# Attention products cut into tiles of 64 rows, paired over two PSUM banks

## The chip, the cores and the metric

One core of a Trainium2 chip runs the whole program in one launch. Its engines are TensorE (PE, with its weight loads as PEld), VectorE (DVE), ScalarE (ACT), GpSimd (POOL) and the DMA engines, whose transfers SyncE (SP) issues. The metric is the device time of one run in microseconds.

## The reference

Three blocks, each added to `x` (32 sequences of 64 tokens, 256 channels). Only the first is touched by the change.

```python
x = x + xattn(layernorm(x), ctx_768, Wq, Wkv, Wproj, bproj)   # 16 heads of 64, 1601 keys of width 192
x = x + state_space(layernorm(x), ...)                          # scan over 64 tokens
x = x + experts(layernorm(x), ...)                              # gated mixture of 8

def xattn(x, y, Wq, Wkv, Wproj, bproj):
    q = heads(x @ Wq);  k, v = heads(y @ Wkv)
    a = softmax(q @ k.T * 64 ** -0.5)
    return merge(a @ v) @ Wproj + bproj
```

## The kernel before

Keys and values are never formed. The query is taken through the key weights (`Q`, 192 wide for each head), so that scores are products of `Q` with the context itself (`yT`, 192 x 1601), and the output is the probabilities times the context (`yN`), which then goes through the value weights. Every fp32 operand stands as two fp16 halves, a high one and the remainder (`hi`, `lo`), and three or four products replace one.

The work is cut into 16 pairs of sequences (`p`) and 16 tiles for each pair (`t` from 0 to 15; `G = 16 p + t`, 256 in all). A tile is 128 rows: 2 heads of 64 tokens of one sequence. For each tile:

- TensorE makes the scores (`score`, lines 624 and 629) in PSUM banks 0 to 3: a remainder product of 64 rows for each of four key chunks, then four products of 128 rows for each.
- VectorE takes two maxima over 801 and 800 keys (`maximum`, line 940) and makes the bias `nb` (line 942). ScalarE makes the exponentials of all 1601 keys in one instruction (line 807).
- VectorE casts them to the high half (`high`, 949), GpSimd subtracts for the low half (`probs_low`, 566), and DMAs turn both (`hT`, `lT`).
- Two tiles later (`BEHIND = 2`) TensorE multiplies them with the context (`gather`, lines 643 to 647) into PSUM bank 6. ScalarE and VectorE normalise (825, 959), ScalarE makes the output's high half (831) and VectorE its low half (`o_low`, 965 and 966, from PSUM). A DMA turns the output (`OT`).

Beside that, each pair needs products for the next or the last pair, put into fixed tiles: the query (`q_half`, 595, tiles 1 and 2), the query through the key weights (`qk_group`, 605, one group of two heads in each of tiles 3 and 5 to 11), the values (`values`, 661, tiles 0 and 4) and the projection (`project`, 672, tiles 1 and 5). This document calls them visits. Each is made by TensorE behind the tile's `gather`, in PSUM bank 7 (the projection in bank 4). ScalarE and VectorE take the result out of PSUM at the end of the same turn of their own loops (for a `qk_group`: `qk_high`, 798, then `qk_low`, 932), and only then may TensorE write the bank again (semaphore `qk_lo`, one count for each group).

All instructions are written out in program order, engine by engine, with semaphores between engines. Nothing is scheduled by a planner: an engine that waits holds up all that stands behind it. GpSimd also cuts one piece of the next context in each tile (`cut`, lines 531 to 554).

```python
for G in range(NT + BEHIND + 5):          # TensorE, lines 722 to 781
    score(G); gather(G - BEHIND)
    ...                                   # the visit of this tile
    pe.wait_ge(qk_lo, HP * (p + 1) + i - 2)
    qk_group(i - 2)
```

## Time and profile before

| | us |
|---|---|
| median of 3 runs (lowest, highest) | 2496.41 (2494.96, 2497.78) |
| the profiled execution | 2493.68 |
| its span, first to last instruction | 2491.8 |
| granted TensorE clock over the span | 0.990 of full speed |
| busy in the span: PE, DVE, ACT, POOL | 2384.9, 1736.6, 1202.7, 1797.6 |

Times inside the program are counted from the first instruction of the profiled execution. A row of the timeline gives the start, the time from the first start to the last end of merged instructions of one line, the engine, the line, the result and operands, and the count. The recorded length of a matmul holds its way through the array, so that matmuls overlap in the record: how long one keeps the next waiting is read from the starts. Tile 0 of the scores starts at 23.1 us and the last at 1853.9 us.

### The profile page before, as it was taken

Reading aid. Unit: us, or ns where it says so; the run is one execution under the profiler, and the core shown is the slowest. Engines: PE = TensorE matmul, PEld = TensorE weight load, DVE = VectorE, ACT = ScalarE, POOL = GpSimd, SP = SyncE. Lnnn points to the kernel's source line nnn. Section 1 sums busy time; section 2 is a strip of 40 time slices with the busy share of each in tenths; the row PEclk is TensorE's granted clock in tenths of the full one; section 3 lists DMA queues with packets and bytes.
Section 4 is the critical chain, followed back from the end, with each engine's and each line's share of the span. In section 5 each row is a group of like instructions: output and inputs, shape, how many; then the busy total and the mean of one; then the engine's idle time right before and its main releaser. Section 6 shows DMA issues by size and latency. Waiting matters only on the chain. (4 is left out here: it accounts for less than half of the span.)

```text
span 2491.8 us, 60918 instructions
## 1 busy us (share of the span) xinstructions
PE 2384.9 (96%) x24180; PEld 1491.5 (60%) x24180; DVE 1736.6 (70%) x3171; ACT 1202.7 (48%) x2510; POOL 1797.6 (72%) x1403
## 2 busy tenths in 40 slices
PE   6999999999999999999999999999998788889998
PEld 3666666666666666666666666666654322256665
DVE  7766666666666666667666666666666899976766
ACT  3444344444434443444444344434335698836765
POOL 6788787878787787878787877878861398855551
PEclk8999999999999999999999999999999899999999
DMA  8888988989897988889898988989993300048885
GB/s 218 166 175 179 180 183 177 183 171 190 171 194 169 179 178 181 184 180 180 174 182 173 193 173 177 182 176 185 186 177 92 73 1 1 1 88 137 136 132 92
DMA packets 1148187, 384.32 MB, mean 154 GB/s; under 512 B 1070272, under 2 KB 1122128, under 8 KB 1147776
## 3 DMA queue, kind: packets, MB, share of 16 engines
q1 hardware_dynamic: 1147904, 380.43, 77.4%
q8 instruction: 191, 3.13, 0.5%
q14 instruction: 92, 0.75, 0.1%
HBM read 111.86 MB, written 4.19 MB: 47 GB/s over the span
## 5 line engine op out<-in xcount | busy, mean ns | idle before, releaser
L643 PE MATMUL psum<-yN,hT 128*128 128x384 f16 x3072 | 775.0, 326 | 4.2 <-DMA lT<-xT 2.9
L644 PE MATMUL psum<-yN,lT 128*128 128x192 f16 x3072 | 753.8, 246 | 0.0
L629 PE MATMUL psum<-yT,Q 128*128 128x512 f16 (+2 forms) x4096 | 745.7, 334 | 0.0
L629 PEld LDWEIGHTS psum<-yT,Q 128*128 128x128 f16 x4096 | 377.6, 97 | 375.6 <-issue 88.7
L566 POOL TENSOR_TENSOR xT<-xT 128x1601 f16<-128x1601 f32 x128 | 413.8, 3233 | 192.7 <-DVE xT L949 159.8
L940 DVE TENSOR_REDUCE mx<-psum 128x1 f32<-128x801 f32 (+1 forms) x512 | 498.5, 987 | 64.5 <-PE psum L629 57.6
L566 POOL TENSOR_TENSOR pl<-prob,ph 128x1601 f16<-128x1601 f32 x128 | 413.9, 3234 | 176.6 <-DVE ph L949 93.6
L807 ACT ACTIVATE prob<-psum,nb 128x1601 f32<-128x1601 f32 x128 | 204.5, 1597 | 505.1 <-DVE nb L942 505.1
L807 ACT ACTIVATE xT<-psum,nb 128x1601 f32<-128x1601 f32 x128 | 204.5, 1597 | 486.3 <-DVE nb L942 486.3
L643 PEld LDWEIGHTS psum<-yN,hT 128*128 128x128 f16 x3072 | 300.8, 98 | 196.2 <-issue 5.1
L949 DVE CAST xT<-xT 128x1601 f16<-128x1601 f32 x128 | 160.8, 1256 | 220.9 <-ACT xT L807 220.9
L644 PEld LDWEIGHTS psum<-yN,lT 128*128 128x128 f16 x3072 | 300.9, 98 | 6.3
L949 DVE CAST ph<-prob 128x1601 f16<-128x1601 f32 x128 | 148.5, 1160 | 221.0 <-ACT prob L807 221.0
L2064 DVE COPY W<-psum 128x1024 f32<-128x1024 f32 (+1 forms) x128 | 141.4, 1105 | 63.3 <-PE psum L1920 63.1
L1611 ACT ACTIVATE h<-hs,dec 128x512 f32<-128x512 f32 x252 | 164.0, 714 | 26.5 <-POOL hs L1665 26.3
L1665 POOL TENSOR_SCALAR hs<-h 128x512 f32<-128x512 f32 x256 | 154.5, 614 | 29.4 <-DVE h L1565 12.0
L1568 DVE SCALAR_TENSOR_TENSOR h<-psum,Bb,h 128x512 f32<-128x512 f32 x252 | 169.9, 743 | 2.9 <-ACT h L1611 2.2
L2029 ACT ACTIVATE W<-psum 128x1024 f32<-128x1024 f32 x128 | 131.1, 1025 | 79.3 <-PE psum L1920 79.3
L547 POOL TENSOR_TENSOR yN<-stage,yN 128x768 f16<-128x768 f32 x96 | 158.1, 1647 | 7.7
L624 PE MATMUL psum<-yT,Q 64*128 64x512 f16 (+2 forms) x1024 | 132.6, 337 | 9.6 <-ACT prob L807 8.1
L959 DVE SCALAR_TENSOR_TENSOR psum<-psum,rden,Olo 128x192 f32<-128x192 f32 x256 | 108.9, 426 | 32.2 <-ACT Olo L825 5.4
L825 ACT ACTIVATE Olo<-psum,rden 128x192 f32<-128x192 f32 x256 | 107.2, 419 | 8.4 <-PE psum L647 8.4
(212 smaller groups left out, 3363.2 us busy)
## 6 DMA issues: line engine op xcount, KB each, us to landing
stage<-in_ctxN SPq DMA_DIRECT2D x96, 384.0 KB
wnat<-in_WF SPq DMA_DIRECT2D x30, 512.0 KB, 5.1
stage<-in_ctxT SPq DMA_DIRECT2D x32, 400.5 KB
stage<-in_ctxT SPq DMA_DIRECT2D x32, 400.0 KB
stage<-in_ctxT SPq DMA_DIRECT2D x32, 200.2 KB
...
OT<-Oh SPq DMA_TRANSPOSE x256, 2.8
...
```

The source lines that it names most:

```text
L547: pool.tensor_tensor(N_[:, m:m + 4, CTX:], v, N_[:, m:m + 4, 0:CTX], ALU.subtract).then_inc(piece_cut, 1)
L566: pool.tensor_tensor(pl[G % 2][:, 0:J], prob[G % 2], ph[G % 2][:, 0:J], ALU.subtract).then_inc(lo_kept, 1)
L629: ins = pe.matmul(psS[:, lo:hi], Q[p % 2][:, q, b, tt * P:(tt + 1) * P], yT[b][:, y, lo:hi], start=False, stop=(n == 3))
L643: pe.matmul(psO[:, 0:2 * CTX], hT[G % 2][:, n, :], yN[b][:, n, :], start=(n == 0), stop=False)
L644: pe.matmul(psO[:, 0:CTX], lT[G % 2][:, n, :], yN[b][:, n, 0:CTX], start=False, stop=False)
L807: act.activation(prob[G % 2], psS, ACT.Exp, bias=nb[:, G % 2:G % 2 + 1], scale=SCALE, accum_out=den[:, G % 4:G % 4 + 1]).then_inc(expd, 1)
L940: dve.tensor_reduce(mx[:, m + n:m + n + 1], psS[:, lo:hi], AX_X, ALU.max).then_inc(maxed, 1)
L949: dve.tensor_copy(ph[G % 2][:, 0:J], prob[G % 2]).then_inc(hi_kept, 1)
L1568: dve.scalar_tensor_tensor(h2[g][:, :], psU[g], Bb[:, g, t:t + 1], h1[g][:, :], ALU.mult, ALU.add).then_inc(h2_done, 1)
L1611: act.activation(h1[g][:, :], hs[g][(t + 1) % 2][:, :], ACT.Copy, scale=dec[:, g, t:t + 1]).then_inc(h1_done, 1)
L1665: pool.tensor_scalar(hs[g][t % 2][:, :], h2[g][:, :], 100.0, -100.0, ALU.min, ALU.max).then_inc(clipped, 1)
L2064: dve.tensor_copy(mixed_out(n, 1, part), mixed_in(n, 1, part)).then_inc(kept_far, 1)
```

## The change

- **Tiles of 64 rows.** Each product of 128 rows in scores, `gather`, query, query through key weights, values and projection becomes two products of 64 rows (`LOWER`, `UPPER`) that write two different PSUM banks and stand side by side. What needs both halves of the rows in one bank is done in two turns (`FIRST`, `SECOND`), with a semaphore `laid` that TensorE raises and waits for itself. The scores use four chunks of about 400 keys. `gather` writes banks 4 and 5, which VectorE adds when it normalises, in SBUF (`On`).
- **Visits over two banks.** One visit now fills banks 6 and 7 (`psW`). There are seven for a pair: the query in tile 0, two groups of `qk` in each of tiles 2, 7, 8 and 9, the values in tile 3, the projection in tile 5 (in pair 0 the query in tile 6, `qk` in tiles 8 to 11). Their first turn stands ahead of the tile's `gather`, the second behind it. A product with the zero half of the key weights is left out. ScalarE and VectorE empty the banks in the next turn of their loops (`evicted`): ScalarE ahead of that tile's exponentials, VectorE behind that tile's maxima.
- **Exponentials in two halves**, each with its own sum and its own count of `expd`.
- **The output's low half by GpSimd** (`out_low`), from SBUF, ahead of `probs_low`, in place of VectorE's `o_low`.
- The cuts and loads of the remainder rows of the context take two blocks of 400 or 401 keys each; their sizes stay.

The diff's core:

```diff
-        def steps(p):
-            return (1, 2, 3, 5, 6, 7, 8, 9, 10, 11) if p else (4, 5, 6, 7, 8, 9, 10, 11, 13, 14)
+        def visit(G):
+            p, t = divmod(G, 16)
+            if p and t == 3:
+                return "values", p - 1, 0
+            if p and t == (5 if p < NPAIR else 4):
+                return "project", p - 1, 0
+            if p % 2 == 0 and p + 2 < NPAIR and t == 12:
+                return "rows", p // 2 + 1, 0
+            if p + 1 < NPAIR:
+                tiles = (0, 2, 7, 8, 9) if p else (6, 8, 9, 10, 11)
+                if t == tiles[0]:
+                    return "q", p + 1, 0
+                if t in tiles:
+                    return "qk", p + 1, tiles.index(t) - 1
+            return "", 0, 0
+        def evicted(G):
+            return G - 1 if G <= NT else G
...
+            def out_low(G):
+                o = Oh[G % 2]
+                pool.wait_ge(o_hi, G + 1)
+                pool.tensor_tensor(o[:, CTX:2 * P], On[G % 2][:, P:CTX], o[:, P:CTX], ALU.subtract)
+                pool.tensor_tensor(o[:, 2 * P:], On[G % 2][:, 0:P], o[:, 0:P], ALU.subtract).then_inc(o_kept, 1)
...
                     factor(ln2, 1, slice(0, NPAIR - 1))
+                if G > BEHIND:
+                    out_low(G - BEHIND - 1)
                 probs_low(G)
...
+            FIRST, SECOND = ((0, LOWER), (1, UPPER)), ((0, UPPER), (1, LOWER))
...
+            def qk_two(m, turn):
+                for c in range(2):
+                    for own, w in ((True, 0), (True, 1), (False, 0)):
+                        for i, rows in (FIRST, SECOND)[turn]:
+                            g, h2 = 2 * m + i, int((rows == UPPER) == own)
+                            ins = pe.matmul(psW[i][:, (2 * c + h2) * P:(2 * c + h2 + 1) * P], WkD[rows, w, g, h2, c * P:(c + 1) * P],
+                                            qT[rows, g, h2, :], start=(turn == c == w == 0 and own),
+                                            stop=(turn == 1 and c == 1 and not own))
+                return ins
...
-                if G:
-                    pe.wait_ge(expd, G)
-
-                for c in (0, 3, 1, 2):
-                    lo, hi = CHUNKS[c]
-                    rows = slice(0, C1) if c < 2 else slice(C1, P)
-                    pe.matmul(psS[:, lo:hi], Q[p % 2][rows, 3, b, tt * P:(tt + 1) * P], yT[b][rows, 1, lo:hi],
-                              start=True, stop=False)
-                for c in range(4):
-                    lo, hi = CHUNKS[c]
-                    for n, (q, y) in enumerate([(0, 0), (1, 1), (0, 2), (2, 0)]):
-                        ins = pe.matmul(psS[:, lo:hi], Q[p % 2][:, q, b, tt * P:(tt + 1) * P],
-                                        yT[b][:, y, lo:hi], start=False, stop=(n == 3))
-                    if c in (1, 3):
-                        ins.then_inc(scored, 1)
+                def product(c, rows, q, y, start, stop):
+                    lo, hi = KEYS[c]
...
+                met = []
+                for half in range(2):
+                    if G:
+                        pe.wait_ge(expd, 2 * (G - 1) + half + 1)
+                    even, odd = 2 * half, 2 * half + 1
+                    product(even, LOWER, 3, 1, True, False)
+                    product(odd, UPPER, 3, 1, True, False)
+                    for q, y in ((0, 0), (1, 1), (0, 2), (2, 0)):
+                        product(even, LOWER, q, y, False, False)
+                        ins = product(odd, UPPER, q, y, False, False)
+                    met.append(first_laid(ins))
+                for half in range(2):
+                    pe.wait_ge(laid, met[half])
+                    even, odd = 2 * half, 2 * half + 1
+                    for n, (q, y) in enumerate(((2, 0), (0, 0), (0, 2), (1, 1))):
+                        product(even, UPPER, q, y, False, n == 3)
+                        ins = product(odd, LOWER, q, y, False, n == 3)
+                    ins.then_inc(scored, 1)
...
+                h, l = hT[G % 2], lT[G % 2]
                 for n in range(JT):
-                    pe.matmul(psO[:, 0:2 * CTX], hT[G % 2][:, n, :], yN[b][:, n, :], start=(n == 0), stop=False)
-                    pe.matmul(psO[:, 0:CTX], lT[G % 2][:, n, :], yN[b][:, n, 0:CTX], start=False, stop=False)
-
-                pe.matmul(psO[:, 0:CTX], hT[G % 2][:, JT, :], yN[b][:, JT, 0:CTX], start=False, stop=False)
-                pe.matmul(psO[:, 0:CTX], lT[G % 2][0:JR + 2, JT, :], yN[b][0:JR + 2, JT, CTX:], start=False, stop=True)\
-                  .then_inc(summed, 1)
-
...
+                    for m, (x, cols) in enumerate(((h, slice(0, CTX)), (h, slice(CTX, 2 * CTX)), (l, slice(0, CTX)))):
+                        for i, rows in enumerate((LOWER, UPPER)):
+                            pe.matmul(psO[i], x[rows, n, :], yN[b][rows, n, cols], start=(n == m == 0), stop=False)
+                for m, (x, cols) in enumerate(((h, slice(0, CTX)), (l, slice(CTX, 2 * CTX)))):
+                    for i, rows in enumerate((LOWER, UPPER)):
+                        ins = pe.matmul(psO[i], x[rows, JT, :], yN[b][rows, JT, cols], start=False, stop=(m == 1))
+                ins.then_inc(summed, 1)
...
+                what, n, m = visit(G)
+                if what == "q":
+                    pe.wait_ge(qk_lo, HP * n)
...
+                    met = first_laid(q_both(n, 0))
+                if what == "qk":
+                    if m == 0:
+                        pe.wait_ge(q_kept, 2 * n + 2)
+                    else:
+                        pe.wait_ge(qk_lo, HP * n + 2 * m)
+                    if m == 1 and n >= 2:
+                        pe.wait_ge(x_added, n - 1)
+                    met = first_laid(qk_two(m, 0))
+                if what == "values":
+                    if n == 0:
+                        pe.wait_ge(wvp_kept, 2 * CUTS)
+                    if n + 2 < NPAIR:
+                        pe.wait_ge(qk_lo, HP * (n + 2) + 2)
...
+                    for i in range(2):
+                        pe.wait_ge(o_turned[i], 8 * (16 * n + 16))
+                    met = first_laid(values(n, 0))
...
                 if BEHIND <= G < NT + BEHIND:
                     gather(G - BEHIND)
+                if what in ("q", "qk", "values", "project"):
+                    pe.wait_ge(laid, met)
+                if what == "q":
+                    q_both(n, 1).then_inc(q_done, 1)
+                if what == "qk":
+                    qk_two(m, 1).then_inc(qk_done, 1)
...
@@ -739,52 +864,12 @@
                     pe.wait_ge(wk_lo, G + 5)
                     pe.wait_ge(qk_lo, G + 4)
                     qk_group(G + 4)
...
-                    values(2 * p - 1)
-                if t == 5 and p:
-                    project(2 * p - 1)
...
-                    elif i < 3:
-                        pe.wait_ge(q_kept, 2 * p + 2 + i)
-                    else:
-                        pe.wait_ge(qk_lo, HP * (p + 1) + i - 2)
...
-                    if i < 2:
-                        q_half(p + 1, i)
-                    else:
-                        qk_group(i - 2)
...
-                act.activation(prob[G % 2], psS, ACT.Exp, bias=nb[:, G % 2:G % 2 + 1], scale=SCALE,
-                               accum_out=den[:, G % 4:G % 4 + 1]).then_inc(expd, 1)
+                for half, keys in enumerate((slice(0, JH), slice(JH, J))):
+                    act.activation(prob[G % 2][:, keys], psS[half], ACT.Exp, bias=nb[:, G % 2:G % 2 + 1], scale=SCALE,
+                                   accum_out=den[:, half, G % 4:G % 4 + 1]).then_inc(expd, 1)
...
+                what, n, m = visit(evicted(G))
+                if what == "q":
+                    for half in range(2):
+                        q_copy(2 * n + half, psW[half])
+                if what == "qk":
+                    for i in range(2):
+                        qk_high(HP * n + 2 * m + i, psW[i])
...
+                what, n, m = visit(evicted(G))
+                if what == "q":
+                    for half in range(2):
+                        q_low(2 * n + half, psW[half])
+                if what == "qk":
+                    for i in range(2):
+                        qk_low(HP * n + 2 * m + i, psW[i])
...
+                if G < NT:
...
                     high(G)
                     reciprocal(G)
...
-                if BEHIND + 1 <= G < NT + BEHIND + 1:
-                    o_low(G - BEHIND - 1)
...
-                if t in steps(p) and p + 1 < NPAIR:
-                    i = steps(p).index(t)
-                    if i < 2:
-                        q_low(2 * p + 2 + i)
-                    else:
-                        qk_low(HP * (p + 1) + i - 2)
```

In the rows of order below, a name is the tile that is written and those that are read, and the brackets hold the semaphores waited for. First TensorE in pair 1: before, the end of a `gather`, one visit of `qk` behind it, and the next scores.

```order
L644 MATMUL psum<-yN,lT 128x192
L646 MATMUL psum<-yN,hT 128x192
L647 MATMUL psum<-yN,lT 128x192
L605 MATMUL psum<-qT,WkD 128x128 [waits qk_lo]
L605 MATMUL psum<-qT,WkD 128x128 x7
L624 MATMUL psum<-yT,Q 128x289 [waits expd]
```

After, the end of the scores of tile 8 in the same pair, then the visit's first turn, then the `gather`.

```order
L694 MATMUL psum<-yT,Q 128x400
L694 MATMUL psum<-yT,Q 128x400 [waits laid]
L694 MATMUL psum<-yT,Q 128x400 x7
L678 MATMUL psum<-qT,WkD 128x128 [waits qk_lo]
L678 MATMUL psum<-qT,WkD 128x128 x11
L728 MATMUL psum<-yN,hT 128x192 [waits lo_turned0,hi_turned0,normed]
L728 MATMUL psum<-yN,hT 128x192 x3
```

The `qk` products, which wait for `qk_lo`, moved from behind the `gather` to ahead of it. Second, VectorE between two tiles with `qk` visits: before, the end of one turn of its loop and the start of the next.

```order
L932 TENSOR_TENSOR Q<-psum,Q 128x2x2x64 [waits qk_hi]
L932 TENSOR_TENSOR Q<-psum,Q 128x2x2x64
L940 TENSOR_REDUCE mx<-psum 128x1 [waits scored] x2
L942 TENSOR_SCALAR nb<-mx 128x1 [waits maxed]
L949 CAST xT<-xT 128x1601 [waits hi_turned0,expd]
L953 RECIPROCAL rden<-den 128x1 [waits expd]
```

After, a whole turn up to the cast.

```order
L1028 TENSOR_REDUCE mx<-psum 128x1 [waits scored] x2
L1030 TENSOR_SCALAR nb<-mx 128x1 [waits maxed]
L1020 TENSOR_TENSOR Q<-psum,Q 128x2x2x64 [waits qk_hi]
L1020 TENSOR_TENSOR Q<-psum,Q 128x2x2x64
L1020 TENSOR_TENSOR Q<-psum,Q 128x2x2x64 [waits qk_hi]
L1020 TENSOR_TENSOR Q<-psum,Q 128x2x2x64
L1037 CAST ph<-prob 128x1601 [waits hi_turned1,expd]
```

The subtractions into `Q` (which raise `qk_lo`) moved from ahead of the next tile's two maxima and its bias to behind them, and four stand there in place of two. Third, GpSimd between two of its long subtractions, before (a cut of the context stands there).

```order
L545 CAST yN<-stage 128x4x192 [waits loaded2,summed]
L547 TENSOR_TENSOR yN<-stage,yN 128x4x192 [waits hi_cut]
L566 TENSOR_TENSOR xT<-xT 128x1601 [waits lo_turned0,hi_kept]
L545 CAST yN<-stage 128x4x192 [waits loaded0]
L547 TENSOR_TENSOR yN<-stage,yN 128x4x192 [waits hi_cut]
```

After:

```order
L603 TENSOR_TENSOR pl<-prob,ph 128x1601 [waits lo_turned1,hi_kept]
L576 CAST yN<-stage 128x4x192 [waits loaded0,summed]
L578 TENSOR_TENSOR yN<-stage,yN 128x4x192 [waits hi_cut]
L596 TENSOR_TENSOR Oh<-On,Oh 128x64 [waits o_hi]
L597 TENSOR_TENSOR Oh<-On,Oh 128x128
L603 TENSOR_TENSOR xT<-xT 128x1601 [waits lo_turned0,hi_kept]
```

Two instructions that wait for ScalarE's `o_hi` came here from VectorE; they stand between the cut and the next long subtraction.

## Rows read from the trace of the kernel before

**Rows 1.** Windows view, one stretch of the attention: length, busy time and count by engine, TensorE clock, DMA.

```profile
200.00:1800.00 1600.00, 1597.63 (x13345) 1047.12 (x13343) 1071.73 (x2136) 670.07 (x1670) 1268.02 (x718) 1.00 0.90 180
```

**Rows 2.** Timeline, TensorE, a tile without a visit: start, length, line, tiles, count.

```profile
1054.69 0.51 PE L624 MATMUL psum<-yT,Q 64*128 64x289 f16 x4
1055.14 2.90 PE L629 MATMUL psum<-yT,Q 128*128 128x289 f16 x16
1057.87 0.33 PE L643 MATMUL psum<-yN,hT 128*128 128x384 f16 x1
1058.03 0.25 PE L644 MATMUL psum<-yN,lT 128*128 128x192 f16 x1
1058.12 0.33 PE L643 MATMUL psum<-yN,hT 128*128 128x384 f16 x1
...
1061.09 0.51 PE L624 MATMUL psum<-yT,Q 64*128 64x289 f16 x4
```

**Rows 3.** Timeline, TensorE, tiles with visits.

```profile
959.86 1.31 PE L661 MATMUL psum<-OT,Wv 128*64 128x128 f16 x40
961.10 0.51 PE L624 MATMUL psum<-yT,Q 64*128 64x289 f16 x4
...
967.39 1.48 PE L672 MATMUL psum<-Wp,R 128*128 128x256 f16 x12
968.70 1.50 PE L595 MATMUL psum<-xh,Wq 128*128 128x128 f16 x24
970.14 0.51 PE L624 MATMUL psum<-yT,Q 64*128 64x289 f16 x4
...
1006.76 0.61 PE L605 MATMUL psum<-qT,WkD 128*128 128x128 f16 x8
1007.30 0.51 PE L624 MATMUL psum<-yT,Q 64*128 64x289 f16 x4
```

**Rows 4.** Timeline, TensorE, a later stage that uses tiles of 32 rows.

```profile
2333.49 0.63 PE L1920 MATMUL psum<-Gbd,wrow 32*128 32x128 f16 x32
2334.05 0.40 PE L1945 MATMUL psum<-eb1s,Gexp 96*128 96x128 f16 x4
```

**Rows 5.** Timeline, VectorE, one tile.

```profile
1008.67 0.74 DVE L932 TENSOR_TENSOR Q<-psum,Q 128x256 f16<-128x256 f32 x2
1009.34 0.41 DVE L1102 TENSOR_TENSOR X<-psum,X 128x256 f32<-128x256 f32 x1
1009.67 2.01 DVE L940 TENSOR_REDUCE mx<-psum 128x1 f32<-128x801 f32 x2
1011.72 0.21 DVE L942 TENSOR_SCALAR nb<-mx 128x1 f32<-128x1 f32 x1
```

**Rows 6.** Timeline, ScalarE, one tile.

```profile
1005.13 1.60 ACT L807 ACTIVATE xT<-psum,nb 128x1601 f32<-128x1601 f32 x1 [3.90 <-DVE nb L942]
```

**Rows 7.** Lines by form, GpSimd, 200 to 1800 us: busy, mean ns.

```profile
L547 POOL TENSOR_TENSOR yN<-stage,yN 128x768 f16<-128x768 f32 x85 | 139.7, 1644 | 6.8
...
L552 POOL TENSOR_TENSOR yN<-stage,yN 64x384 f16<-64x384 f32 x28 | 25.6, 914 | 2.2
...
L580 POOL TENSOR_TENSOR X<-X,bpr 128x256 f32<-128x256 f32 x14 | 10.2, 726 | 0.0
```

**Rows 8.** Timeline, TensorE, end of the attention; in brackets idle before and releaser.

```profile
1860.14 0.25 PE L647 MATMUL psum<-yN,lT 67*128 67x192 f16 x1
1862.56 0.36 PE L643 MATMUL psum<-yN,hT 128*128 128x384 f16 x1 [2.17 <-DMA lT<-xT]
...
1867.25 0.25 PE L647 MATMUL psum<-yN,lT 67*128 67x192 f16 x1
...
1884.42 0.66 PE L692 MATMUL psum<-ident,yT 128*128 128x128 f32 x4 [2.91 <-DVE yT L994]
```

**Rows 9.** Windows view, two stretches behind idle time.

```profile
1862.71:1866.12 3.41, 3.41 (x16) 2.15 (x15) 0.34 (x2) 0.00 (x0) 1.90 (x1) 0.50 0.73 166
1886.60:1890.00 3.40, 3.40 (x6) 1.34 (x5) 0.00 (x0) 0.00 (x0) 0.00 (x0) 0.50 0.91 308
```

254 lines of the change are left out of this document (130 added, 124 removed).

## Prediction

> **What bounds the kernel now.** I read the windows view first. Between 200 and 1800 us TensorE is busy for all but 2.4 us of 1600, at the full clock, and no other engine passes 80% [rows 1]. The reader should not stop there, since a busy record hides short losses. The timeline of a tile without a visit shows them: it takes 1061.09 - 1054.69 = 6.40 us from one score to the next [rows 2]. Within it a 384-column and a 192-column product follow each other in 0.25 us (0.245 over twelve of them), 0.425 ns a column. The scores have 16 products over 1601 keys, 6404 columns, and 801 columns of 64-row products that run two by two; the gather has 12 x 576 + 2 x 192 = 7296. Together 14,501 columns, or 6.16 us. The rest, 0.24 us, stands mostly where TensorE goes from 128 rows to 64 and back: the four 64-row products hold 0.45 us, for 801 columns that are worth 0.34. So TensorE bounds each tile, and streams nearly all the time; what the change can win there is the going back and forth, and what it can lose is any wait that it puts on TensorE.
>
> **Tiles of 64 rows.** The columns stay: 18 pairs of about 400 columns in the scores and 38 pairs of 192 in the gather. Do pairs run side by side at the full rate? 32 products of 32 rows, four abreast, are followed after 0.56 us by the next kind, 8 x 0.056 us and one switch of 0.11 [rows 4], where 128 columns of a full product cost about the same 0.06 (24 in 1.44 us) [rows 3]. So a set costs what one product costs. 18 x 0.170 + 38 x 0.083 = 6.21 us, against 6.40: 0.19 us a tile, over 256 tiles 49 us gained. The ends: 0.24 (61 us), all that is not columns, and nothing at all, if the small fixed part of a product (below) is not shared by a pair.
>
> The Trainium skill, page TensorEngine Tiling (Array Packing), section Instruction Overhead, speaks against this part: each matmul carries about 60 cycles on trn2, and small pieces pay it in full. A tile gets some 81 matmuls more (about 141 in place of 60, visits shared out); read as an addition to each, 60 cycles at 2.4 GHz are 25 ns, an estimate from that page of 2.0 us a tile, and the sum would be about 3160 us. The trace doesn't agree: 192 columns take 0.083 us between starts, of which the columns leave 3 ns [rows 2].
>
> **Visits.** A qk group costs 6.83 - 6.40 = 0.43 us now (0.54 in the rows, 0.1 of it a switch that the tile has anyway), eight of them 3.5; the zero half left out, four visits of 12 pairs x 0.056 are 2.7. The query (two of 1.44, less the switch) and the projection (two of 1.31) stay at 2.7 each. The values, two of 1.24, become 40 sets of 0.056 and four switches to 64 columns, 2.6 [rows 3]. That is 0.5 us a pair, 8 us in all; between 0 and 15.
>
> **The wait ahead of the gather.** This is the large term. A visit's first turn now stands between scores and gather, and waits until VectorE has emptied the two banks of the last visit. Where two visits stand in neighbouring tiles, that happens in the very tile in which TensorE waits, and in the order of VectorE it stands behind both maxima. So: qk in tile 8 waits for qk of tile 7, tile 9 for tile 8, and the values in tile 3 for qk of tile 2; in pair 0 it is tiles 9, 10 and 11. Pairs 0 to 14 give 3 x 15 = 45 waits. The length of one, counted from the end of the scores: the first half's count is raised 4 pairs earlier (0.68), plus the way through the array (0.17, since a record of 0.25 stands for a spacing of 0.083 [rows 2]) and the handing over (0.04): the first maximum starts 0.47 us before the end. From there two maxima 2.01, bias 0.04 + 0.21, then four subtractions, 3 x 0.33 + 0.41 = 1.40 by the spacing of those recorded, with 0.04 on either side: 3.7 us [rows 5]. So TensorE waits about 3.2 us, 45 x 3.2 = 144 us. Nothing covers it: the gather, which needs nothing of this, stands behind it in TensorE's order, and the exponentials that run meanwhile were covered by the gather before. The ends are 3.0 (135 us; the instructions alone leave no less) and 3.6 (162 us), if they lengthen.
>
> **The clock after it.** The only wait of this kind in the attention now is at its end: after 2.17 us without work the gather from 1862.56 to 1867.33 takes 4.77 us in place of 3.10 [rows 8, 2], because for 3.41 us the granted clock is 0.50, 1.2 GHz [rows 9]. After another 2.91 us of idling it is again 0.50 in the next stretch [rows 8, 9]. A wait of 3.2 us should bring the same, up to 1.67 us each time. Where the low clock begins before the wait ends, part of it costs nothing: I take 1.25, 45 x 1.25 = 56 us. The ends are 0 and 75.
> The Trainium skill, page TensorE: Matmul & The Clock Gate, section What's actually happening, has the throttle as the default state that activity releases; by that rule none of the 45 waits is spared, and the sum is the one with this term.
>
> **What else moves.** The half exponential is worth about 0.9 us (half of 1.60 and a fixed part [rows 6]); in a tile without a visit the first half ends 0.3 us before the next scores want it, the second with as much to spare behind the first turn of that half. Cost nothing; each 0.1 us beyond the cover would cost 26 us. GpSimd gets the output's low half: by the slope between 768 and 384 elements, 1.90 ns each with 0.18 fixed [rows 7], two instructions of 128 and 64 are 0.73 us. GpSimd has 1268.02 / 1600 x 7.18 = 5.69 us of work in a tile [rows 1] (7.18 being the mean from tile 0 to tile 255, 1830.8 / 255), so 6.4 in all: above the 6.21 of a tile without a visit, under the mean of 7 and more. It falls behind by 0.2 us a tile in a run of five or six and catches up at the waits; 5 us. The ends are 0 and 30, the latter if the two cost twice 0.726 like the addition of 256 elements [rows 7]. On VectorE the two output subtractions go, and one more tiny addition comes, off TensorE's path: nothing. At the end the last pair's values and projection now wait for all 16 outputs: 3 us more.
>
> **Sum.** -49 - 8 + 144 + 56 + 5 + 3 = +151 us. The profiled execution took 2493.68 us (span 2491.8), so 2645; the median of the runs shown stands 2.7 higher, so 2647.
>
> **The rivals.**
> - The waits come, the clock holds: 2647 - 56 = 2591. For it: the idle stretches in the rows lie at the end, with other work around them. Against it: both that I cite fell, and they were shorter.
> - The fixed part counts for each product, not for each pair: 0.0027 us x 81 x 256 = 56 us more, 2703. For it: nothing here has 64-row pairs back to back for long. Against it: four abreast cost one.
> - GpSimd sets the pace in the tiles between: 25 us more, 2672. For it: 6.4 against 6.21. Against it: 45 waits in which it catches up.
> - The other side, faster: VectorE is done with the banks about when the scores end, so the first turn waits for little; then neither the waits nor the clock's fall come, 2647 - 144 - 56 = 2447. It decides in tiles 3, 8 and 9, below (49 + 8) / 45 = 1.3 us a wait. For it: four subtractions alone are 1.4 us. Against it: the order puts two maxima and a bias of 2.3 us ahead of them, and the maxima need the scores.
>
> **How the numbers follow.** Forecast 72%, clock holds 13%, fixed part 5%, GpSimd 4%, no wait 6%. All but the last are slower: slower 0.93, faster 0.05, within 0.2% (about what a measurement of this kernel can tell from no change) 0.02, which the last shares out. The range goes from 2560, under the clock rival with waits of 3.0 and the larger gain, to 2705, where the clock costs 75, the waits 162 and GpSimd some of its 30.
>
> **What would show it.** Tiles without a visit at about 6.2 us; TensorE idle for about 3.2 us ahead of a qk or values product in tiles 3, 8 and 9, with VectorE's subtraction into Q as releaser, 45 times; a granted clock of 0.50 behind most of these; low output by GpSimd at about 0.7 us a tile. I am wrong if tile 8 takes 7 us like tile 7, if unvisited tiles stay at 6.4 or rise, or if the clock stays at full speed through the waits.

## The result and the profile after the change

The changed kernel takes 2707 us (median of four runs, 2699 to 2709) against 2497 before: ratio 1.084, 95% interval 1.082 to 1.085. That is 60 us more than predicted and 2 us above the upper end of the range. The profiled execution has a span of 2707.3 us against 2491.8. The last tile's scores start 206 us later than before, so all but 9 us were lost in the attention.

The windows view over the stretch of [rows 1], and windows over neighbouring parts of one pair: the tile with the values visit (tile 3), tiles 4 to 7, tiles 8, 9 and 10. Columns as there: length, busy time and count of TensorE, its weight loads, VectorE, ScalarE, GpSimd, then TensorE's clock and the DMA share.

```profile
200.00:1800.00 1600.00, 1452.03 (x28230) 1168.73 (x28226) 1004.50 (x1714) 664.56 (x1900) 1383.64 (x1041) 0.96 0.85 162
955.96:970.25 14.29, 10.66 (x279) 8.74 (x273) 8.93 (x15) 4.76 (x17) 14.13 (x11) 0.88 0.73 127
970.25:998.39 28.14, 28.14 (x576) 22.82 (x570) 16.04 (x28) 11.49 (x32) 20.75 (x16) 1.00 0.94 168
998.39:1009.85 11.46, 8.57 (x144) 6.90 (x139) 8.11 (x14) 4.27 (x16) 11.38 (x10) 0.85 0.78 164
1009.85:1019.77 9.92, 7.03 (x142) 5.44 (x138) 5.46 (x12) 3.96 (x13) 6.43 (x7) 1.00 0.66 139
1019.77:1025.97 6.20, 6.20 (x119) 4.88 (x114) 3.85 (x8) 2.86 (x8) 4.04 (x3) 1.00 0.76 172
```

TensorE was busy for all but 2.4 us of the 1600; now it idles for 148. Its own work has become shorter: a tile without a visit takes 6.20 us [rows 2: 6.40]. In the pair shown the idling stands in tiles 3, 8 and 9, and in the first two the clock falls as well. The timeline of TensorE in that pair and the next one shows the pauses (start, length, line; in brackets the idle time before and what ended it). The last two rows are a query visit, which follows its scores without one:

```profile
962.83 2.13 PE L743 MATMUL psum<-OT,Wv 64*64 64x128 f16 x80 [3.63 <-DMA OT<-Oh]
...
1004.50 0.82 PE L678 MATMUL psum<-qT,WkD 64*128 64x128 f16 x12 [2.89 <-DVE Q L1020]
...
1015.96 0.51 PE L678 MATMUL psum<-qT,WkD 64*128 64x128 f16 x12 [2.89 <-DVE Q L1020]
...
1060.08 3.24 PE L694 MATMUL psum<-yT,Q 64*128 64x401 f16 x36
1063.14 1.52 PE L667 MATMUL psum<-xh,Wq 64*128 64x128 f16 x48
```

L678 are the first turns of qk visits, L743 those of the values. The view of waits sums them up (total us, times, longest):

```profile
PE psum L678 <- DVE Q L1020: 92.6, 31, 5.9
PE psum L743 <- DMA OT<-Oh: 49.1, 14, 4.2
PE psum L728 <- DMA lT<-xT: 23.8, 24, 2.9
PE psum L728 <- DMA lT<-pl: 15.9, 19, 1.6
...
PE psum L728 <- DVE On L1048: 7.9, 13, 0.7
...
PE psum L743 <- DVE Q L1020: 5.8, 2, 2.9
```

The 45 predicted waits are the first line, the last, and 12 of the 14 waits of the second, where the releaser was not predicted; together 141 us. The other two of the second line are in tile 3 of the last pair and at the end. The waits ahead of the gathers (L728), 48 us, are new: 40 us end when the low half lands, 8 when VectorE has normalised the output of the gather before. Where they stand shows in the lengths of the tiles, from one tile's first score product to the next one's, mean over pairs 1 to 14 (the runs e1 to e18 follow below):

| us | before | after | e1 | e7 | e8 | e17 | e18 |
|---|---|---|---|---|---|---|---|
| tile 3 | 6.84 | 14.06 | 10.56 | 14.50 | 14.54 | 15.62 | 9.68 |
| tiles 8 and 9 | 13.66 | 22.17 | 14.29 | 14.96 | 22.26 | 21.86 | 14.22 |
| tiles 12 to 15 | 25.98 | 27.91 | 28.03 | 28.22 | 27.04 | 25.89 | 26.17 |
| 16 tiles | 114.0 | 127.1 | 119.1 | 122.2 | 126.6 | 126.4 | 115.7 |

Without any wait the 16 tiles would take 110.3 us: 16 x 6.21, the query and the projection 2.67 each, four qk visits of 0.66, the values 2.6, and the turned rows, 0.66 in every second pair. So TensorE's own work fell by 3.7 us a pair; tiles 3, 8 and 9 add 13.7 and tiles 12 to 15 add 2.7 (they would be 25.2). 14 pairs lose 182 us, the first and the last pair 24 together, the end 9. In the last pair, where hardly any visits stand between, the gathers wait 7.4 us.

Lines by form, GpSimd over the stretch of [rows 7], and VectorE's cast over the whole span (busy, mean ns | idle before): the two output subtractions are L596 and L597, the addition of 256 elements is L617 [rows 7: 726 ns].

```profile
L596 POOL TENSOR_TENSOR Oh<-On,Oh 128x64 f16<-128x64 f32 x200 | 157.6, 788 | 186.7 <-ACT Oh L919 183.3
...
L597 POOL TENSOR_TENSOR Oh<-On,Oh 128x128 f16<-128x128 f32 x201 | 86.5, 430 | 0.0
...
L617 POOL TENSOR_TENSOR X<-X,bpr 128x256 f32<-128x256 f32 x13 | 19.1, 1471 | 0.0
```

```profile
L1037 DVE CAST ph<-prob 128x1601 f16<-128x1601 f32 x128 | 208.0, 1625 | 179.4 <-ACT prob L893 178.9
```

The two take 1.2 us a tile, not 0.73, and 64 elements take longer than 128. The cast took 1.16 to 1.26 us before. The timelines of the two engines in tiles 13 to 15 show why (VectorE first, then GpSimd):

```profile
920.09 2.56 DVE L1037 CAST ph<-prob 128x1601 f16<-128x1601 f32 x1 [1.40 <-ACT prob L893]
922.58 0.20 DVE L1042 TENSOR_SCALAR rden<-den 128x1 f32<-128x1 f32 x1
```

```profile
919.16 0.85 POOL L569 CAST yT<-stage 64x800 f16<-64x800 f32 x1
920.09 1.72 POOL L571 TENSOR_TENSOR yT<-stage,yT 64x800 f16<-64x800 f32 x1
921.88 0.93 POOL L596 TENSOR_TENSOR Oh<-On,Oh 128x64 f16<-128x64 f32 x1
922.78 0.42 POOL L597 TENSOR_TENSOR Oh<-On,Oh 128x128 f16<-128x128 f32 x1
923.17 3.22 POOL L603 TENSOR_TENSOR pl<-prob,ph 128x1601 f16<-128x1601 f32 x1
926.33 0.82 POOL L576 CAST yN<-stage 128x768 f16<-128x768 f32 x1
```

The cast starts with GpSimd's L571 at 920.09 and lasts until 922.65; L571 ends at 921.81, and what is left, 0.84 us, is 0.16 less than a cast takes alone (1.00 us in e2). L596 starts at 921.88 and ends at 922.81, 0.16 us behind the cast; alone it takes 0.30 (e5). So in these rows the one that comes second does most of its work only when the other has ended. GpSimd has no idle time here at all, and it comes round every 7.1 to 7.4 us.

This is the rule of the Trainium skill, page SBUF — State Buffer, section Who interferes with whom: a VectorE instruction in a mode that uses two ports, or with two operands in SBUF, and a GpSimd instruction that reads SBUF exclude each other for their whole length, and the one that starts second blocks. The trace agrees, with 2.56 us for a cast of 1.0 and 0.93 for a subtraction of 0.30; so does e2.

### The profile page after: what moved, and what is told of

Its sections match the earlier page's. It is cut to its first block and busy times, and to the rows that moved or that the text cites. A ratio compares the mean times of both kernels' runs of the same rounds, so it can differ in the third digit from the quotient of the medians.

```text
span 2707.3 us, 102542 instructions
## 1 busy us (share of the span) xinstructions
PE 2409.8 (89%) x44708; PEld 1782.4 (66%) x44708; DVE 1782.3 (66%) x2915; ACT 1281.4 (47%) x3022; POOL 2113.1 (78%) x1915
## 5 line engine op out<-in xcount | busy, mean ns | idle before, releaser
L728 PE MATMUL psum<-yN,hT 64*128 64x192 f16 x12288 | 831.2, 251 | 47.8 <-DMA lT<-xT 23.8
L694 PE MATMUL psum<-yT,Q 64*128 64x400 f16 (+1 forms) x9216 | 832.4, 330 | 4.5 <-ACT prob L893 3.3
L728 PE MATMUL psum<-yN,lT 64*128 64x192 f16 x6144 | 782.5, 250 | 0.0
L694 PEld LDWEIGHTS psum<-yT,Q 64*128 64x128 f16 x9216 | 459.7, 94 | 293.4 <-issue 11.2
L728 PEld LDWEIGHTS psum<-yN,hT 64*128 64x128 f16 x12288 | 589.2, 98 | 90.7 <-issue 47.4
L893 ACT ACTIVATE xT<-psum,nb 128x801 f32<-128x801 f32 (+1 forms) x256 | 235.6, 926 | 490.8 <-DVE nb L1030 490.8
L893 ACT ACTIVATE prob<-psum,nb 128x801 f32<-128x801 f32 (+1 forms) x256 | 235.6, 926 | 448.1 <-DVE nb L1030 444.0
L596 POOL TENSOR_TENSOR Oh<-On,Oh 128x64 f16<-128x64 f32 x256 | 196.6, 768 | 242.9 <-ACT Oh L919 238.3
L728 PEld LDWEIGHTS psum<-yN,lT 64*128 64x128 f16 x6144 | 327.2, 98 | 1.9
L913 ACT ACTIVATE On<-psum,rden 128x192 f32<-128x192 f32 x256 | 106.7, 417 | 234.8 <-PE psum L732 234.3
```

The lines of the kernel that those rows point to most:

```text
L596: pool.tensor_tensor(o[:, CTX:2 * P], On[G % 2][:, P:CTX], o[:, P:CTX], ALU.subtract)
L694: return pe.matmul(psum[:, SHIFT[c // 2] + lo:SHIFT[c // 2] + hi], Q[p % 2][rows, q, b, tt * P:(tt + 1) * P], yT[b][rows, y, lo:hi], start ...
L728: pe.matmul(psO[i], x[rows, n, :], yN[b][rows, n, cols], start=(n == m == 0), stop=False)
L893: act.activation(prob[G % 2][:, keys], psS[half], ACT.Exp, bias=nb[:, G % 2:G % 2 + 1], scale=SCALE, accum_out=den[:, half, G % 4:G % 4 + ...
```

## The experiments

Each kernel is the changed kernel with the edits shown, unless it says otherwise. Ratios are to the kernel before, with 95% intervals; the kernel before took 2495 to 2501 us beside them. Idle times and tile lengths are those of the profiled execution.

### The waits of the visits: e1, e7, e3

**e1**: the first turn of a visit stands behind the gather.

```diff
+                if BEHIND <= G < NT + BEHIND:
+                    gather(G - BEHIND)
                 what, n, m = visit(G)
...
                     met = first_laid(project(n, 0))
-                if BEHIND <= G < NT + BEHIND:
-                    gather(G - BEHIND)
```

> The first turn of each visit is issued behind the gather, like the second; all else as in the changed kernel. Theory (TensorE's waits ahead of the gather and the low clock behind them made most of the loss): tiles 8 and 9 fall from 11.6 and 9.9 us to about 7.1, tile 3 from 13.8 to about 9, each visit pays about 0.2 us because its second turn now waits for the end of its first, and the tiles 12 to 15 stay near 6.6 to 7.2; about 2520 us. Rival (GpSimd sets the pace, and the waits only take up slack that it leaves): the tiles between stretch instead, not under 2640 us. Second rival (64-row tiles run slower than 128-row ones): tile 4, without a wait, above 6.4 us.

Measured: 2588.9 us, 1.036 (1.034 to 1.037), 118 us below the changed kernel. Tiles 8 and 9 fall from 22.2 to 14.3 us, tile 3 to 10.6, and the clock is 1.00 from 200 to 1800 us. The visits' place ahead of the gather, with the clock that falls behind the waits, is shown as the largest part. But 2589 is 69 above what was expected. Tiles 12 to 15 keep 28 us and a qk visit takes 0.91 us in place of 0.66, as its second turn stands right behind its first and waits for it; both were expected. What was not: the values still wait (18.9 us), and the waits for the low half at the gathers grow from 40 to 64 us, now in tiles 0, 10 and 11 too, which take 10.2, 6.6 and 6.7 us.

**e7**: VectorE empties the banks of a visit ahead of the maxima; TensorE's order stays.

```diff
-                if G < NT:
-                    maximum(G)
...
                 what, n, m = visit(evicted(G))
...
+                if G < NT:
+                    maximum(G)
```

> The changed kernel with one thing moved: VectorE empties the banks of a visit ahead of the tile's two maxima, not behind them; TensorE's order stays as changed. Theory: in tiles 8 and 9 the first turn then waits only for the emptying itself, about 1 us in place of 2.9, and the clock falls less often; in tile 3 the values wait for the last output to land, not for VectorE, so that tile keeps about 3 us of idling. Together some 30 x 2 us of waits and 30 us of clock less: about 2610. Rival (the waits are set by ScalarE's copies or by the output alone, not by the place of VectorE's subtractions): tiles 8 and 9 stay at 10 to 11.5 us and the time at 2700.

Measured: 2629.6 us, 1.052 (1.049 to 1.056), 20 above the theory's 2610 and far below the rival's 2700. The waits of this kernel:

```profile
PE psum L743 <- DMA OT<-Oh: 55.9, 16, 4.1
...
PE psum L678 <- DVE Q L1020: 13.6, 29, 1.4
```

The 92.6 us behind VectorE have become 13.6, so it is the place of the emptying behind the maxima that costs them. Tile 3, as expected, keeps its wait although its banks are now empty early: there the last output of the pair before, still on its way, sets the end. In e9 (below), where the outputs come earlier, the same pause, 3.3 us, ends with VectorE.

**e3**: products without use (26 or 29 pairs of 64 rows into the unused columns of the gather's banks) fill the 45 waits.

```diff
+                if p + 1 < NPAIR and t in ((3, 8, 9) if p else (9, 10, 11)):
+                    if G > BEHIND:
+                        pe.wait_ge(normed, G - BEHIND)
+                    keep_busy(29 if t == 3 else 26)
```

> Ahead of the 45 visits that wait, TensorE makes 26 (in tile 3: 29) pairs of 64-row products of 256 columns each, 2.8 to 3.2 us, into columns of banks 4 and 5 that nothing reads; the waits themselves stay. Theory (the low clock behind the waits costs half of the 131 us of work that the profile shows in such stretches): no low clock at tiles 3, 8 and 9, tile 8 at 10.0 us in place of 11.6; about 2645 us. Rival (the low clock falls on time in which TensorE would wait anyway): 2700 us or more.

Measured: 2671.9 us, 1.069 (1.067 to 1.071): 35 us less, at a clock of 1.00, half way between theory and rival. Tile 8 falls from 11.5 to 9.9 us, as expected, tile 9 keeps its median of 9.92, and tile 3 wins only 0.7, since the output that it waits for doesn't come earlier. The clock rows of the changed kernel say the same (behind the pauses of tiles 3, 8 and 9):

```profile
962.83:967.20 4.37, 4.37 (x116) 4.00 (x118) 2.44 (x3) 0.32 (x3) 4.37 (x4) 0.61 0.73 150
1004.50:1009.00 4.50, 4.50 (x76) 4.40 (x78) 2.35 (x3) 1.08 (x5) 4.42 (x6) 0.64 0.77 190
1015.00:1019.00 4.00, 3.04 (x78) 3.05 (x80) 2.18 (x6) 2.03 (x7) 2.06 (x3) 1.00 0.75 173
```

After the first two most of the stretch is at 1.2 GHz, after the third none of it, although TensorE idled for 2.89 us in tile 8 and in tile 9.

### GpSimd's new work and VectorE's cast: e2, e4, e5, e8, e9, e12

**e2** and **e4**: VectorE makes the low halves, from the same two SBUF operands; e4 has e1's edit too.

```diff
-                pool.tensor_tensor(o[:, CTX:2 * P], On[G % 2][:, P:CTX], o[:, P:CTX], ALU.subtract)
...
+                dve.tensor_tensor(o[:, CTX:2 * P], On[G % 2][:, P:CTX], o[:, P:CTX], ALU.subtract)
```

> The low half of the output is made by VectorE again, now from SBUF, behind its cast; all else as in the changed kernel. Theory (GpSimd's two instructions cost the 30 to 40 us that TensorE idles ahead of the gathers of tiles 12 to 15, no more): those tiles fall to 6.2 to 6.6 us, the cast from 1.6 back to about 1.2 us, tiles 3, 8 and 9 stay within 0.5 us; about 2660 us. Rival (GpSimd sets the pace): about 2500 us.

> Both edits of the first two runs: visits behind the gather, the output's low half by VectorE. Theory: nothing is left of the two causes, tiles without a visit 6.2 us, a sum of 111 to 112 us for the 16 tiles of a pair against 114.0 before; about 2465 us, faster than the kernel before. Rival (something else of the change costs time, such as 64-row tiles, halved exponentials or the end of the attention): 2500 us or more.

Measured: 3258.3 us, 1.304 (1.302 to 1.306), and 3153.2 us, 1.261 (1.259 to 1.263). Both theories failed, and so did e2's rival; e4 lies in its rival's range (2500 or more), but for a reason that the rival did not name. VectorE and GpSimd of e2 in one tile:

```profile
1129.45 3.15 DVE L1045 TENSOR_TENSOR Oh<-On,Oh 128x64 f16<-128x64 f32 x1
1132.52 0.94 DVE L1046 TENSOR_TENSOR Oh<-On,Oh 128x128 f16<-128x128 f32 x1
```

```profile
1129.29 3.23 POOL L598 TENSOR_TENSOR pl<-prob,ph 128x1601 f16<-128x1601 f32 x1 [3.91 <-DVE ph L1028]
```

64 elements on VectorE last until GpSimd's 3.23 us are over, 3.13 us in the mean. Before the change the same subtraction, with one operand in a bank, took 0.20 us. So e2 could not tell what it was made for; it showed the exclusion instead.

**e5**: ScalarE makes the cast.

```diff
-                dve.tensor_copy(ph[G % 2][:, 0:J], prob[G % 2]).then_inc(hi_kept, 1)
+                act.activation(ph[G % 2][:, 0:J], prob[G % 2], ACT.Copy).then_inc(hi_kept, 1)
```

> The changed kernel, with the cast of the probabilities to their high half taken from VectorE and given to ScalarE; everything else stays, GpSimd's two output subtractions and the visits too. In the changed kernel's trace VectorE's cast and GpSimd's instructions never run beside each other: whichever starts second lasts until the first ends and then its own time. Theory (the cast and GpSimd exclude each other, and the two new subtractions have moved GpSimd's instructions into the casts): without the cast GpSimd's subtraction of 64 elements takes 0.30 us in place of 0.77, GpSimd has 6.4 us a tile in place of 7.4, TensorE's waits for the turned low half in tiles 12 to 15 (39 us) go, the 45 visit waits stay; 2675 us. Rival (GpSimd has simply too much work of its own for a tile of 6.2 us, VectorE has no part in it): the waits in tiles 12 to 15 stay, 2700 us or more.

Measured: 2699.7 us, 1.082 (1.078 to 1.086). L596 is back at 305 ns without the cast beside it, so the collision is shown:

```profile
L596 POOL TENSOR_TENSOR Oh<-On,Oh 128x64 f16<-128x64 f32 x256 | 78.2, 305 | 288.4 <-ACT Oh L925 284.3
```

But tiles 12 to 15 stay at 27.6 us: the rival's time, with the theory's mechanism. ScalarE's cast takes 1.54 us and stands behind another copy, so about as much was put in as taken out.

**e8**: without GpSimd's two subtractions; the low halves of the attention's outputs stay zero, and SyncE turns an output as soon as its high half is there.

```diff
-                if G > BEHIND:
-                    out_low(G - BEHIND - 1)
                 probs_low(G)
```

> The changed kernel without GpSimd's two output subtractions: the low halves of the attention's outputs stay zero, which the values product then reads; all else is as changed. In e5 the subtraction was back at 0.30 us, but tiles 12 to 15 still took 27.6 us together against 27.9 (24.8 would be four of 6.21), so either GpSimd's added work or the chain behind it holds them. Theory (GpSimd's added work, 0.7 us of its own and as much again while VectorE's cast holds it up, makes 7.1 us a tile and so sets tiles 12 to 15): they come down to 6.2 to 6.4 us each, about 45 us in all, 2660 to 2670 us; the 45 visit waits stay at about 3 us. Rival (the chain from the exponentials over the cast, GpSimd's 3.2 us and the turning is longer than three tiles of 6.2 whatever GpSimd does besides): tiles 12 to 15 stay at 6.6 us or more, 2690 or more.

Measured: 2694.5 us, 1.078 (1.075 to 1.082), as its rival said: all of GpSimd's new work is worth 13 us, and tiles 12 to 15 still take 27.0. The cast is still held up, mean 1.43 to 1.50 us, now by GpSimd's cutting of the next context.

**e9**: VectorE makes the low halves with one operand in a bank, in place of ScalarE's high half and GpSimd's subtractions. TensorE's next gather waits for the last of the new instructions, since they read its banks.

```diff
+                dve.scalar_tensor_tensor(o[:, 0:CTX], psO[1], r, n[:, :], ALU.mult, ALU.add).then_inc(o_hi, 1)
...
+                dve.scalar_tensor_tensor(n[:, :], psO[1], r, o[:, 0:CTX], ALU.mult, ALU.subtract).then_inc(normed, 1)
...
+                dve.scalar_tensor_tensor(o[:, CTX:2 * P], psO[0][:, P:CTX], r, n[:, P:CTX], ALU.mult, ALU.add)
+                dve.scalar_tensor_tensor(o[:, 2 * P:], psO[0][:, 0:P], r, n[:, 0:P], ALU.mult, ALU.add).then_inc(o_kept, 1)
```

> The changed kernel with the output's low half made by VectorE with at most one operand from SBUF: high half = bank 5 x factor + (bank 4 x factor) written straight as the 16-bit half, then bank 5 x factor - high half, then that + bank 4 x factor in two pieces; ScalarE's copy of the high half and GpSimd's two subtractions go. In e2 VectorE's subtraction of 64 elements with both operands in SBUF took 3.13 us beside GpSimd's 3.23; with one operand in a bank I expect about 0.4 us for 192 elements and no holding up. Theory (two SBUF operands are what made e2 slow): VectorE has some 1.1 us more a tile, GpSimd as little as before the change, tiles 12 to 15 come down to 6.2 to 6.5 us; 2660 to 2675 us, 590 below e2. Rival (VectorE in its order has no place for 1.1 us more, so the maxima start late): every tile grows by 0.3 us or more, 2740 and above.

Measured: 2708.1 us, 1.085 (1.082 to 1.088). The new instructions take 0.28 to 0.42 us each and collide with nothing (the cast is at 1.00 to 1.06 us), 550 us below e2: that is the theory's point on the operands. Tiles 12 to 15 take 27.3 us all the same, neither the theory's time nor the rival's. What the gathers wait for has changed, though: the banks, which VectorE now holds longer.

```profile
PE psum L718 <- DVE Oh L1038: 26.5, 58, 3.1
...
PE psum L718 <- DMA lT<-pl: 5.2, 6, 2.2
```

**e12**: the cast as a multiplication that also keeps a sum, and the reciprocal ahead of the next cast.

```diff
-                dve.tensor_copy(ph[G % 2][:, 0:J], prob[G % 2]).then_inc(hi_kept, 1)
+                dve.tensor_scalar(ph[G % 2][:, 0:J], prob[G % 2], 1.0, 0.0, ALU.mult, ALU.add,
+                                  accum_out=spare[:, G % 2:G % 2 + 1]).then_inc(hi_kept, 1)
...
+                if 1 <= G <= NT:
+                    reciprocal(G - 1)
...
-                    reciprocal(G)
```

> The changed kernel with two edits on VectorE. The cast of the probabilities is written as a multiplication by one that also keeps a sum, which nothing reads: an estimate of 1.7 to 1.9 us in place of 1.0 alone, but I expect it not to exclude GpSimd. And the sum and reciprocal of the denominators (0.32 us by spacing) move from behind the cast to ahead of the next one, where VectorE waits for the exponentials anyway. What would then set tiles 12 to 15: GpSimd 3.23 + 0.72 + 2.5 = 6.45 us, VectorE's round with ScalarE (cast 1.9, addition 0.31, maxima 1.91, bias 0.25, exponentials 1.96) 6.3 us. Theory (a round of 6.7 to 7.1 us through VectorE's cast and GpSimd's work, which exclude each other, sets these tiles in the changed kernel and in e8): GpSimd's subtraction of 64 elements takes 0.30 us, the cast has one length, tiles 12 to 15 take 25.3 to 26 us together in place of 27.9; about 2680 us. Rival (the transfers hold them: DMA engines are busy 84 to 98% in all of these kernels): 27 us or more as in e5, e8 and e9, though the cast has one length.

Measured: 2708.5 us, 1.085 (1.084 to 1.087). The cast has one length, 1825 ns, and L597 (the 64 elements here) 306 ns: no collision. Tiles 12 to 15: 27.2 us, the rival's number.

### The transfers, and the way from scores to gather: e14 to e17

**e14**, **e15** and **e16**: from the fourth sequence on, the loads of the contexts are cut to 64 columns of each large piece, in e12, in e13 (below) and in the kernel before. The rest of the keys then stays that of earlier sequences.

```diff
-                if part < 2:
+                if K >= 3 * PIECES and part < 2:
+                    lo = half_cols(part).start
+                    sp.dma_start(s[:, 0:64], yt[0:P, lo:lo + 64]).then_inc(done, 16)
...
```

> e12 with the loads of the contexts cut, from the fourth head and batch on, to 64 columns of the 384 to 801 of a piece: the keys and context rows behind the early ones are stale. The order of all engines and queues stays, and GpSimd cuts the same pieces. Theory (e12's rest of 2 us in tiles 12 to 15 is the turned halves landing late behind the loads on the same 16 DMA engines): these tiles come down from 27.2 to 25.2 to 25.6 us (24.8 and 0.66 for the turned rows in every second tile 12), the output lands earlier before tile 3, 2660 to 2680 us. Rival (some engine's own round, or SyncE's time to issue, still holds them): 26.8 us or more, within 10 us of e12's 2708.

> e13 with the loads cut in the same way. Theory (transfers): the idling of TensorE ahead of the gathers, some 4 us a pair in e13, goes, and a pair falls from 117.9 to 113 or 114 us: 2490 to 2510 us. Rival (an engine's round or the issuing): within 15 us of e13's 2568.

> The kernel before the change with its loads cut in the same way. If the transfers are a limit only since the change (theory), it stays within 5 us of 2496; if they already held the kernel before, it falls by 15 us or more.

Measured: 2699.8 us, 1.080 (1.077 to 1.084); 2560.2 us, 1.026 (1.023 to 1.028); 2495.6 us, 1.000 (0.999 to 1.001). From 200 to 1800 us the DMA engines' busy share falls from 0.88 to 0.73 (e12 to e14) and from 0.96 to 0.82 (e13 to e15), the time by 9 and 8 us; tiles 12 to 15 of e14 take 26.9 us. So the loads hold next to nothing in any of the three. The turnings, which stay, were not taken away in any run.

What e5, e8, e12 and e14 share with the changed kernel is the way from a tile's scores to its gather, two tiles later. In the changed kernel, for tile 13: the scores end at 916.4 (start 913.36 and 3.06 of spacing), the cast ends at 922.65, GpSimd's subtraction at 926.4, and the turning starts at 926.42 and lands 3.7 us later, at 930.1. TensorE takes up the gather at 930.41. In this gather VectorE comes last, whose normalising stands behind the stretched cast and the maxima in its order (TensorE, then VectorE):

```profile
926.49 3.24 PE L694 MATMUL psum<-yT,Q 64*128 64x401 f16 x36
930.41 0.34 PE L728 MATMUL psum<-yN,hT 64*128 64x192 f16 x4 [0.68 <-DVE On L1048]
```

```profile
929.96 0.40 DVE L1048 SCALAR_TENSOR_TENSOR On<-psum,rden,On 128x192 f32<-128x192 f32 x1
```

14.0 us over two tiles is 7.0 a tile. A tile of 6.20 leaves 12.4. For the gathers in tiles 12 to 15 of pairs 1 to 14 the low half decides in 25 of 37 waits. These are the steps of the way for them, in us behind the end of the scores, means:

| us | before | after | e8 | e12 |
|---|---|---|---|---|
| bias made | 1.45 | 1.92 | 1.72 | 1.68 |
| exponentials made | 3.17 | 3.88 | 3.68 | 3.65 |
| cast made | 4.31 | 5.59 | 5.28 | 5.50 |
| GpSimd's subtraction made | 7.64 | 9.60 | 8.61 | 8.94 |
| low half landed | 11.55 | 13.61 | 13.09 | 13.21 |

Before, 12.8 us were to be had (two tiles of 6.40) and 11.55 were needed. The way grew by 2.06 us: 0.47 up to the bias, 0.24 by the exponentials in two halves, 0.57 by the cast, 0.68 by GpSimd's new instructions ahead of its subtraction and 0.10 in the landing. e8 and e12 each take some of it away and stay above 12.4.

**e17**: in a gather the low half's products come last, 26 pairs later, and wait there.

```diff
-                pe.wait_ge(lo_turned[G % 2], 16 * (G // 2 + 1))
                 h, l = hT[G % 2], lT[G % 2]
...
+                pe.wait_ge(lo_turned[G % 2], 16 * (G // 2 + 1))
+                for n in range(JT + 1):
```

> The changed kernel with one edit on TensorE: within a gather the 26 pairs of products with the turned high half come first and the 13 pairs with the turned low half last, and the wait for the low half stands between them, 2.1 us later; in tiles 12 to 15 of the changed kernel the way from the end of a tile's scores to the landing of its low half is 14.1 us, and the gather that needs it stands two tiles later, so a tile can't take less than 7.05 us. Theory (this way, two tiles long, sets them; e5, e8, e9, e12 and e14 each took a piece of it away and put a like piece in, or left 13 us): tiles 12 to 15 fall from 27.9 to 25.3 to 26.3 us, 2675 us. Rival (the round through VectorE's cast and GpSimd, which has no idle time there and takes 7.07 us, sets them): 27.2 us or more, 2700.

Measured: 2697.8 us, 1.079 (1.078 to 1.081). Tiles 12 to 15 fall from 27.9 to 25.9 us, which is the theory's number; no other edit so far had brought them under 26.8. The time falls by 9 us only, not by the theory's 32. Waits of this kernel:

```profile
PE psum L678 <- DVE Q L1022: 92.6, 31, 5.9
PE psum L745 <- DMA OT<-Oh: 72.1, 16, 6.4
...
PE psum L734 <- DMA lT<-xT: 2.8, 7, 1.2
...
PE psum L734 <- DMA lT<-pl: 1.0, 2, 0.5
```

Of the 40 us of waits for the low half 3.8 are left (L734), and the wait for the last output in tile 3 has grown from 49.1 to 72.1 us (tile 3 from 14.1 to 15.6). That output comes over GpSimd and SyncE's queue, no earlier than before: what TensorE wins in tiles 12 to 15 it waits for in tile 3 of the next pair.

### A version without these waits: e6, e10, e11, e13, e18

e6 is e5 with e1's edit, e10 is e9 with it, e11 is e10 with the output turned ahead of the probabilities, e13 is e12 with both, e18 is e13 with e17's edit.

```diff
+                if G > BEHIND and G % 16 != 3:
+                    turn_o(G - BEHIND - 1)
...
                     sp.dma_start_transpose(hT[G % 2][:, :, :], ph[G % 2]).then_inc(hi_turned[G % 2], 16)
-                if G > BEHIND:
-                    turn_o(G - BEHIND - 1)
...
+                if G > BEHIND and G % 16 == 3:
+                    turn_o(G - BEHIND - 1)
```

> The same with the first turn of each visit moved behind the gather, as in e1, which took 2589 us with GpSimd busy 93% of the attention. Theory (what keeps e1 at 7.44 us a tile is that the cast of 1.0 us and GpSimd's 6.4 us share one way to the memory, 7.4 together): with the cast on ScalarE the tiles without a visit come down to 6.2 to 6.5 us and those with a visit to about 7, 2490 us, some 100 below e1 and about level with the kernel before. Rival (e1 is held by the length of the chain from exponentials to turned halves, or by the transfers themselves, 0.94 of whose time is taken): 2560 to 2600.

> e9 with the first turn of each visit behind the gather, as in e1. Theory (e1's 7.1 us a tile is GpSimd's added work and the cast that excludes it): the tiles without a visit come to 6.2 to 6.4 us, 2470 to 2500 us, level with the kernel before or 1% below it. Rival (the chain from the exponentials to the turned halves holds e1 and e6, and it isn't shorter here): 2560 or more.

> e10 with one more edit: SyncE issues the turning of an output ahead of the two turnings of the probabilities, not between them (behind them in tile 3 of a pair, where it has to wait for the values product). Theory (the values product in tile 3 waits only since the last output is turned behind the high half of a later tile): the wait of 1.6 us ahead of the values product, 22 us in e1 and e6, goes: 20 to 25 us below e10, 2450 to 2480. Rival (the wait moves into the turned halves, which now stand behind the output in the queue): within 5 us of e10.

> e12 with the first turn of each visit behind the gather (e1) and the outputs turned first (e11). Theory: no wait of 3 us, no fall of the clock, no round above 6.45 us: a pair of 113 us against 113.85 before the change, 2475 to 2500 us, level with the kernel before or up to 1% below. Rival (the transfers hold it, as their share of 0.98 in e11 suggests): within 20 us of e11, 2540 to 2580.

> e13 with the same edit; there no engine has a round above 6.45 us, and the way is 12.9 us. Theory (the way): the 4 to 5 us a pair that TensorE idles ahead of the gathers go, a pair takes 113 us, 2485 to 2505 us, level with the kernel before. Rival (something that none of these edits touched): within 20 us of e13, 2545 or more.

| | us | ratio (95%) |
|---|---|---|
| e6 | 2578.1 | 1.032 (1.030 to 1.034) |
| e10 | 2572.7 | 1.031 (1.029 to 1.033) |
| e11 | 2559.4 | 1.026 (1.023 to 1.028) |
| e13 | 2568.5 | 1.028 (1.027 to 1.030) |
| e18 | 2534.6 | 1.013 (1.011 to 1.015) |

The times of e6, e10 and e13 are those of their rivals: 11 to 20 us below e1, whichever engine does the work. The reason is not the same in all: in e10 and e11, as in e9, most waits at the gathers end with VectorE's last new instruction (72 waits, 34.8 us, and 67, 29.8), not with a turned half. e11 shows 13 of its 20 to 25 us; the wait for the output that was to go was 8.3 us in e10, not 22. e18 is 34 us below e13: the way a second time, though short of the theory's 2485 to 2505; here the outputs are turned first, and tile 3 stays at 9.7 us (9.8 in e13). None beats the kernel before. What e18 still loses: about 31 us in the attention and 9 at its end. Its visits cost 0.24 us more each (e1), seven a pair, which is 25 us. TensorE idles some 46 us from 200 to 1800 us, and the DMA engines are busy all the time:

```profile
200.00:1800.00 1600.00, 1554.05 (x30966) 1232.25 (x30963) 1143.04 (x2116) 724.02 (x2099) 1394.25 (x1152) 1.00 1.00 179
```

The longest of its waits at the gathers are now for the turned high half (31 waits, 20.9 us). Whether the transfers would then be the limit was not settled: e14 to e16 were run where the way still was.

## Why the prediction was wrong

- **Tiles of 64 rows, visits.** These were right: 6.20 us for 6.21; the query and the projection 2.67 for 2.7, four qk visits 2.64 for 2.7, the values 2.6. Gained: 3.7 us a pair, so 59 us over 16 pairs for 57.
- **The waits ahead of the gather.** Right in place, number and sum: 141 us of idling for 144. In tiles 8 and 9 they are 2.89 us for 3.2, by VectorE, as worked out (e7). In tile 3 they are 3.5, and what ends 12 of the 14 is the last output, which the prediction had not seen; VectorE's emptying, which it named, ends the other two, at 2.9 us (and 13 in e9, at 3.3). That the short waits and the long ones make up for each other is luck. Tile 3 of the last pair has such a wait too, 3.5 us.
- **The clock.** Right in sum, wrong in count. Tiles 3, 8 and 9 lose 13.7 us a pair; over pairs 1 to 14 that is 192 us, of which 130 are the idling, so 62 for the clock where 56 stood for all 15. But it falls behind 13 of the 14 waits in tile 3, 13 in tile 8 and 4 in tile 9; with pair 0 it stays up behind 14 of the 45, where the prediction spared none. Fewer falls, each about 2 us in place of 1.25: that the sum agrees is luck. Giving the clock back saves 35 us (e3), not all.
- **What else moves: the step that failed.** The prediction gave 5 us to GpSimd, with a bound of 30, and nothing to the halved exponential. Tiles 12 to 15 lose 2.7 us a pair, 38 us over pairs 1 to 14. Two things were missed. It took 0.73 us for the two subtractions by their elements; they take 1.2, since VectorE's cast and GpSimd exclude each other, which also stretches the cast to 1.6 (e5 and e12 show it). And it compared each engine's work with a tile, 6.4 against 6.21, but never added up the way from the scores over maxima, exponentials, cast, subtraction and turning to the gather, which has two tiles of time. A shorter tile makes that time shorter by 0.4 us, and the change makes the way longer, from 11.55 to 13.61 us where 12.4 is to be had. The halved exponential does not hold up the scores (4.5 us in all), as predicted, but it is 0.24 us of this. e8 shows that GpSimd's instructions alone are worth 13 us, e17 that the wait for the low half sets these tiles.
- **The end.** 9 us for 3; it was not tested.
- **The rivals.** "GpSimd sets the pace in the tiles between" came nearest: GpSimd is indeed without idle time in tiles 13 to 15 of the pair shown. But e17, in which GpSimd has the same work, brings these tiles down to 25.9 us, so it is GpSimd's place on the way that costs them, more than its pace; and the price of 25 us was too small. Against the rival of the fixed part stands the 6.20 us of a tile.

The terms mis-sized are thus 5 for 38 and 3 for 9. Most of what remains of the 60 us between forecast and time stands in the first and the last pair, some 4 and 15 us beyond what was counted above (in the last pair 7.4 of it are waits ahead of the gathers, 3.5 the wait in tile 3), and in tiles 1 and 2, where small waits ahead of the gather add 0.4 us a pair. No run was made for these.
